# FFN graph edges with a clamped source: from gathered messages to a count per destination

## What was changed

- The sort key gets one more bit, set for edges whose source is clamped or whose destination is padding, so that within the whole list these edges stand behind the others, again in tiles of one destination block each. Blocks are counted twice, once for either kind, by a second set of one-hot masks and a second run of the counting matmuls.
- The fused loop gathers at most 672 tiles (168 groups of four). The tiles behind them, four for each of the 53 trips, 212 in all, are only counted: a one-hot in bf16 of their destinations times a column of ones, added to a count per destination. After the loop the count times the one message of row 6249 is added to the accumulator.
- The trips stay 53. In the first four and the last five trips each slot still holds a gathered group. In the 44 trips between, three slots hold one and the fourth holds only the experts' matmuls.
- The terms of a tile are made by one matmul of 24 columns in place of three of 8 columns, and VectorE adds the three parts.

```diff
-FFN = Graph("ffn", E2, 4, 1, False, 848)
+FFN = Graph("ffn", E2, 4, 1, False, 884)
 assert GNN.pe * 8 == SC and GNN.s * GNN.tp <= SC
 assert FFN.edges == P << FFN.log and FFN.pe == P
 TURNS = FFN.cols // P
-assert FFN.fits % (U * TG) == 0 and GNN.fits == GNN.s
+GATHERED = 672
+LAST_ROW = 64
+assert FFN.fits % TG == 0 and GATHERED % (U * TG) == 0 and GNN.fits == GNN.s
...
+                if g is FFN:
+                    step(dve.tensor_scalar(by_row, withs[g], float(N), None, ALU.is_ge))
+                    step(dve.scalar_tensor_tensor(by_row, ids[g], float(NP), by_row, ALU.is_ge, ALU.max))
+                    step(dve.scalar_tensor_tensor(room[:, 0:c], by_row, 8.0, room[:, 0:c], ALU.mult, ALU.add))
+                    step(dve.tensor_copy(digit, room[:, 0:c]))
+                else:
+                    step(dve.tensor_copy(blk[:, 0:c], room[:, 0:c]))
+                top_k = blk_k if g is GNN else digit.rearrange("p (k c) -> p k c", c=CW)
                 for h in range(TOPS):
-                    dve.tensor_scalar(high[:, :, h, :], blk_k, float(h), None, ALU.is_equal).then_inc(masks_ready, 1)
+                    dve.tensor_scalar(high[:, :, h, :], top_k, float(h), None, ALU.is_equal).then_inc(masks_ready, 1)
...
+                    step(dve.tensor_scalar(by_row, by_row, 27, None, ALU.logical_shift_left))
+                    step(dve.tensor_tensor(room[:, 0:c], room[:, 0:c], by_row, ALU.bitwise_or))
...
                 dve.wait_ge(crossed, gi + 1)
-                n = TOPS * CW
-                step(dve.tensor_tensor(room.bitcast(F32)[0:n, 0:P], ps_cross, r["same"][0:n, :], ALU.mult))
-                step(dve.tensor_reduce(r["counts"][0:n, :], room.bitcast(F32)[0:n, 0:P].rearrange("p (l c) -> p l c", c=CW), AX.X, ALU.add))
-                dve.tensor_tensor(r["apart"][0:n, :].rearrange("p (h l) -> p h l", h=TOPS),
-                                  r["counts"][0:n, :].unsqueeze(1).broadcast_to([n, TOPS, 8]),
-                                  r["group"][0:n, :].unsqueeze(2).broadcast_to([n, TOPS, 8]), ALU.mult).then_inc(apart_ready, 1)
+                if g is FFN:
+                    for h in range(TOPS):
+                        dve.tensor_scalar(high[:, :, h, :], top_k, float(h + 8), None, ALU.is_equal).then_inc(masks_ready, 1)
+                take_apart(ps_cross)
                 dve.wait_ge(counted, gi + 1)
+                if g is FFN:
+                    step(dve.tensor_copy(r["size"][:, 0:NB], ps_count[:, 0:NB]))
+                    dve.wait_ge(crossed, 3)
+                    take_apart(ps_cross_by_row)
+                    dve.wait_ge(counted, 3)
+                    step(dve.tensor_copy(r["size"][:, NB:], ps_count_by_row[:, 0:NB]))
...
+            cross(FFN, 2 * (TOPS + 8), ps_cross)
+            cross(FFN, 2 * (TOPS + 8) + TOPS, ps_cross_by_row)
+            total_of(1, ps_count)
+            total_of(2, ps_count_by_row)
...
+                step(dve.scalar_tensor_tensor(m.fits[:, :], upto[0:1, NB:NB + 1], float(GATHERED), m.fits[:, :], ALU.is_le, ALU.mult))
...
+        k = 0
         for i in range(before):
             for u in range(U):
-                group(i, 0, i, u)
+                group(i, 0, i, u, (k, k // U, k % U))
+                k += 1
         with eng.Fori(1, last // NE) as j:
             for q in range(NE):
                 for u in range(U):
-                    group(j * NE + q, j, q, u)
+                    at = q * (U - 1) + u
+                    group(j * NE + q, j, q, u, (j * (NE * (U - 1)) + U + at, j * (U - 1) + 1 + at // U, at % U) if u < U - 1 else None)
...
-            eng.dma_start(lanes_at[u], m.lanes[g][bass.ds(k * TG, TG), :].unsqueeze(0).broadcast_to([P, TG, P])
-                          ).then_inc(lanes_in[u], 16)
-
+            eng.dma_start(lanes_at[o], m.lanes[g][bass.ds(k * TG, TG), :].unsqueeze(0).broadcast_to([P, TG, P])
+                          ).then_inc(lanes_in[o], 16)
+
+        eng.dma_start(last_row, m.table[g][N - 1:N, :].broadcast_to([P, g.row])).then_inc(last_row_in, 16)
         loop(eng, group)
...
+            eng.tensor_reduce(ps_e[o], ps_parts[o].rearrange("p t (c w) -> p t w c", c=3), AX.X, ALU.add).then_inc(terms_joined, 1)
             eng.wait_ge(gathered[u], arrivals * (16 * TG))
+            eng.wait_ge(terms_joined, k + 1)
             eng.tensor_tensor(z3[o], rows[u][:, :, g.acc + H:], ps_e[o], ALU.mult).then_inc(z_ready, 1)
...
+        def counted_hots(i):
+
+            lanes = lane[:, bass.ds(i * TG + GATHERED, TG)].unsqueeze(2).broadcast_to([P, TG, P])
+            eng.tensor_tensor(counted_hot, lanes_of_block.unsqueeze(1).broadcast_to([P, TG, P]), lanes,
+                              ALU.is_equal).then_inc(hot_ready, 1)
+
+        def add_count(i):
+            word = next_word(eng, i + groups)
+            for t in range(TG):
+                at = count[:, bass.ds(block_of(word, t), 1)]
+                if not isinstance(i, int) or i or t:
+                    eng.wait_ge(count_added, i * TG + t)
+                eng.tensor_tensor(at, at, ps_counted[:, t:t + 1], ALU.add).then_inc(count_added, 1)
+
+        def group(i, j, q, u, at):
+            if at is not None:
+                k, r, o = at
+                word = next_word(eng, k)
+                if is_group(k + 3):
+                    node_one_hots(k + 3, (o + 3) % U, r + 1 + (o + 3) // U)
+                if is_group(k + 1):
+                    messages(k + 1, (o + 1) % U)
+                add(k, word)
+                if u == 0:
+                    add_count(i)
+                if is_group(k + 2):
+                    products(k + 2, (o + 2) % U, r + 1 + (o + 2) // U)
+                if u == 1 and (not isinstance(i, int) or i + 1 < trips):
+                    counted_hots(i + 1)
...
+        step(eng.memset(count, 0.0))
+        step(eng.memset(one, 1.0))
+        counted_hots(0)
...
+        eng.wait_ge(last_row_in, 16)
+        step(eng.tensor_tensor(loops, m.both[:, :, :], last_row[:, g.acc + H:].unsqueeze(1).broadcast_to([P, NB, 2 * H]), ALU.mult))
+        step(eng.tensor_tensor(loops[:, :, 0:H], loops[:, :, 0:H], loops[:, :, H:], ALU.max))
         loop(eng, group)
+        eng.wait_ge(count_added, TG * trips)
+        eng.wait_ge(added, TG * groups)
+        all_of_last = m.slots[:, x.size + U * TG * g.row:][:, 0:NB * g.acc].rearrange("p (b h w) -> p b h w", b=NB, h=H)
+        step(eng.tensor_tensor(loops[:, :, 0:H], loops[:, :, 0:H], count[:, 0:NB].unsqueeze(2).broadcast_to([P, NB, H]), ALU.mult))
+        step(eng.tensor_tensor(all_of_last, loops[:, :, 0:H].unsqueeze(3).broadcast_to([P, NB, H, W]),
+                               last_row[:, 0:g.acc].rearrange("p (h w) -> p h w", h=H).unsqueeze(1).broadcast_to([P, NB, H, W]), ALU.mult))
+        step(eng.tensor_tensor(own, own, all_of_last, ALU.add))
...
-                for c in range(3):
-                    ins = nc.tensor.matmul(ps_e[o][:, t, :], one_hot_t[o][:, t, :],
-                                           m.terms[:, bass.ds(b, 1), c, :].rearrange("p o w -> p (o w)"),
-                                           start=c == 0, stop=c == 2)
+                ins = nc.tensor.matmul(ps_parts[o][:, t, :], one_hot_t[o][:, t, :],
+                                       m.terms[:, bass.ds(b, 1), :, :].rearrange("p o c w -> p (o c w)"), start=True, stop=True)
             ins.then_inc(terms_at_edges, 1)
 
-        def sums(k, u):
+        def sums(k, u, counts, i=None):
+
             eng.wait_ge(messages_ready, k + 1)
             if not isinstance(k, int) or k:
                 eng.wait_ge(added, k * TG)
+            if not isinstance(counts, int) or counts:
+                eng.wait_ge(count_added, counts * TG)
+            if i is not None:
+                eng.wait_ge(hot_ready, i + 1)
+                for t in range(TG):
+                    nc.tensor.matmul(ps_counted[:, t:t + 1], counted_hot[:, t, :], one, start=True, stop=True)
             for t in range(TG):
                 ins = nc.tensor.matmul(ps_sum[:, t, :], one_hot[u % 2][:, t, :], rows[u][:, t, 0:g.acc], start=True, stop=True)
             ins.then_inc(summed, 1)
 
-        def group(i, j, q, u):
-            k = i * U + u
-            word = next_word(eng, i, u)
-            terms(k, u, word)
-            if is_group(k - 2):
-                sums(k - 2, (u - 2) % U)
+        def group(i, j, q, u, at):
+            if at is not None:
+                k, r, o = at
+                terms(k, o, next_word(eng, k))
+                if is_group(k - 2):
+                    sums(k - 2, (o - 2) % U, i + (u == 3), i if u == 2 else None)
```

More of the change, by code:

```diff
@@ L67, in __init__ @@
         self.tp, self.pe, self.j = tp, tp * P, TG // tp
-        most = (edges + NB * (self.pe - 1)) // self.pe if aligned else -(-edges // self.pe) + NB - 1
+        most = (edges + NB * (self.pe - 1)) // self.pe if aligned else -(-edges // self.pe) + 2 * NB - 1
         self.s = -(-most // (U * self.j)) * U * self.j
@@ L339, in sort_and_project @@
```

(140 more changed lines are left out.)

5 lines of the change are left out of this document (2 added, 3 removed).

## What the kernel has to compute

```python
N, D, HEADS, NUM_EXPERTS, N_EDGES = 6250, 256, 4, 4, 131072
h = (x_flat @ W_gat).reshape(M, HEADS, NUM_EXPERTS)
src = concatenate([edge_index[0], arange(M)])      # edge_index is drawn from 0 to 8191, M is 6250
dst = concatenate([edge_index[1], arange(M)])
e = leaky_relu(a_src[src] + a_dst[dst], negative_slope=0.2)
ee = exp(e - segment_max(e, dst)[dst])
alpha = ee / (segment_sum(ee, dst)[dst] + 1e-16)
agg = segment_sum(h[src] * alpha[:, :, None], dst) + b_gat
scores = layernorm(agg).reshape(16 columns -> HEADS, NUM_EXPERTS).mean(over heads)
w = softmax(top2(scores))
out = sum over experts of w[e] * (gelu(x @ W1[e] + b1[e]) @ W2[e] + b2[e])
```

## The kernel as it stood

| what | value |
|---|---|
| time, median of 3 runs | 4050.85 us (4045.24 to 4051.55) |
| the profiled execution | 4042.61 us, span 4040.8 us |
| busy over the span | PE 84%, DVE 66%, PEld 66%, POOL 53%, ACT 38% |
| mean granted TensorE clock | 0.885 |

### Profiler output for the unedited kernel

One profiled execution on the slowest core, in us unless ns is written; L12 is line 12 of the kernel. 1 busy time (PEld: TensorE's weight loads), 2 busy tenths in 40 slices (PEclk: granted clock), 3 DMA queues, 4 the chain that ended last, 5 costly groups with the idle time before them and its releaser, 6 DMA issues. The chain is left out here.

```text
span 4040.8 us, 87134 instructions
## 1 busy us (share of the span) xinstructions
PE 3407.9 (84%) x20840; PEld 2650.4 (66%) x20841; DVE 2675.9 (66%) x6527; ACT 1545.5 (38%) x4391; POOL 2141.8 (53%) x2264
## 2 busy tenths in 40 slices
PE   2977757739999889999999999975699999999984
PEld 2766646627777767777777777765576777777773
DVE  8988888966666766666666666656454554455547
ACT  5433312235555555555555555546111111111103
POOL 0000000027777777777777777750477777777770
PEclk7988879869988998898988989985799999999967
DMA  3110121137777777777777777781233333343338
GB/s 120 60 36 34 34 75 61 42 81 216 218 214 215 224 226 213 215 216 216 217 212 217 219 217 217 216 159 52 42 67 65 66 67 64 65 67 66 65 50 319
DMA packets 343830, 550.20 MB, mean 136 GB/s; under 512 B 73016, under 2 KB 242959, under 8 KB 343552
## 3 DMA queue, kind: packets, MB, share of 16 engines
q1 hardware_dynamic: 220706, 310.36, 25.6%
q0 software_dynamic: 94192, 208.34, 21.7%
q10 hardware_dynamic: 28782, 29.85, 2.6%
HBM read 492.68 MB, written 55.65 MB: 136 GB/s over the span
## 5 line engine op out<-in xcount | busy, mean ns | idle before, releaser
L1606 POOL DMA_INDIRECT slots<-gnn_table,slots x1391 | 1326.5, 954 | 533.9 <-issue 340.5
L1389 POOL DMA_INDIRECT slots<-ffn_table,slots x848 | 801.7, 945 | 418.0 <-issue 235.7
L1782 PE MATMUL bank<-slots 128*128 128x260 f32 x3424 | 985.2, 438 | 1.5 <-DVE slots L1714 1.5
L1661 ACT ACTIVATE slots<-iota_n,weights 128x128 f32<-128x128 f32 x1712 | 546.8, 390 | 786.1 <-PE bank L1782 785.8
L1782 PEld LDWEIGHTS bank<-slots 128*128 128x128 f32 x3424 | 702.9, 216 | 111.0 <-issue 1.9
L1722 DVE TENSOR_TENSOR acc<-acc,bank 128x260 f32 x856 | 361.6, 422 | 314.2 <-PE bank L1782 210.3
L1714 DVE TENSOR_TENSOR slots<-slots,four_banks 128x1040 f32<-128x1040 f32 x428 | 529.3, 1237 | 14.7
L1775 PE MATMUL four_banks<-weights 128*128 128x272 f32 x1926 | 508.9, 401 | 7.1 <-ACT slots L1670 6.6
L1763 PEld LDWEIGHTS four_banks<-terms,slots 128*128 128x128 bf16 x5136 | 252.5, 97 | 358.7 <-issue 283.7
L1763 PE MATMUL four_banks<-terms,slots 128*128 x5136 | 309.3, 170 | 206.7 <-DVE slots L1714 189.8
L1775 PEld LDWEIGHTS four_banks<-weights 128*128 128x128 f32 x1926 | 378.6, 197 | 86.2 <-ACT slots L1670 5.2
(11 more groups left out here) (358 smaller groups left out, 4092.0 us busy)
## 6 DMA issues: line engine op xcount, KB each, us to landing
weights<-gnn_table SPq DMA_DIRECT2D x321, 408.0 KB
slots<-gnn_lanes SPq DMA_DIRECT2D x428, 128.0 KB
slots<-ffn_lanes SPq DMA_DIRECT2D x212, 128.0 KB, 3.0
expert_rows<-slots SPq DMA_DIRECT2D x48, 512.0 KB
slots<-gnn_table,slots POOLq DMA_INDIRECT x1391
wide<-expert_rows SPq DMA_DIRECT2D x8, 2048.0 KB, 14.3
slots<-ffn_table,slots POOLq DMA_INDIRECT x848
weights<-gnn_offsets SPq DMA_DIRECT2D x107, 96.0 KB, 3.8
```

What stands on the lines that cost most here:

```text
L1389: eng.indirect_dma_start(out=rows[u][:, t, :], out_offset=None, in_=m.table[g], in_offset=bass.IndirectOffsetOnAxis(ap=slot_index[u][:, t: ...
L1606: eng.indirect_dma_start(out=rows[u][:, t, :], out_offset=None, in_=m.table[g], in_offset=bass.IndirectOffsetOnAxis(ap=slot_index[u][:, t: ...
L1661: ins = eng.activation(one_hot[u][:, t, :], m.iota_n[:, :], ACT.Square, scale=-1.0, bias=lane[:, bass.ds(k * TG + t, 1)])
L1782: last = nc.tensor.matmul(ps_sum[u % 2][t // g.tp], one_hot[u][:, t, :], rows[u][:, t, 0:g.acc], start=t % g.tp == 0, stop=t % g.tp == g.t ...
```

## Measured

The kernel now needs 0.97% more time.

| | before | after |
|---|---|---|
| time, median of 6 runs | 4049.78 us (4045.24 to 4051.55) | 4091.84 us (4071.59 to 4095.40) |
| ratio to before, 95% interval | | 1.0097 (1.0077 to 1.0118) |
| span of the profiled execution | 4040.8 us | 4090.7 us |
| first and last gather of the FFN loop start at | 2869.18 and 3936.49 us | 2895.34 and 3971.35 us |
| one trip of the loop, mean of 36 | 20.12 us | 20.40 us |

The account below looks back on a forecast made before the run. GpSimd's gathers bound the loop narrowly before, TensorE in 44 trips after; -128 us from shorter trips, +25 for remaining waits and slow clock, +22 added work gave -81 us: 3970 us, between 3930 and 4010 us.

Parts of the forecast that it names:

- GpSimd paced the loop before: Fused loop before the change: GpSimd slightly ahead of TensorE, 1.26 us a gather, 20.2 us a trip of sixteen.
- its own 17.3 us a trip: 44 lightened trips: TensorE becomes the limit, 18.9 - 1.2 - 0.6 + 0.2 = 17.3 us, 2.9 us less each.
- 25 us in all taken back for waits and slow-clock stretches: Fused loop: 25 us of the 128 us gain given up for waits and slow-clock stretches that remain.
- The size of TensorE's work: TensorE's trip: 18.9 us, less 1.2 for one group and 0.6 for term matmuls, plus 0.2 for counting.
- 128 - 25 = 103 us: Fused loop: 128 us gained over 44 trips, less 25 us for remaining waits and slow-clock stretches.
- The added work around the loop, 22 us: Outside the loop's trips: 16 us for masks, full-width operations, second counting and wider block operations, about 6 us around the loop.
- 16 had been estimated: Added path work: seven more masks, some five full-width operations, a second counting and wider block operations, 16 us.
- The way in which it would end slower: Fused loop: groups starve, TensorE waits every trip, 22.2 us a trip, about 4160 us; chance of slower 0.04.
- one slow slot of 9.57 us: TensorE in each trip of the slower case: one slot like that behind a VectorE wait, 4.9 us over usual.
- 0.2 us had been put down: TensorE's trip in the fused loop: the counting adds perhaps 0.2 us.

## Afterwards

### Why the prediction was wrong

The forecast was 3970 us, faster by 81 us; the kernel came out at 4091.84 us, slower by 1%.

1. **That GpSimd paced the loop before: borne out by the rows.** Its gathers stood 1.26 us apart with 25 us of 800 us spent on waits for other engines, and sixteen of them make 20.2 us, where a trip took 20.12 us. No run made the gathers alone fewer. When VectorE's order was changed in the kernel before, where GpSimd still had sixteen gathers a trip, the trip stayed at 20.13 us, which fits.
2. **That TensorE would then run at its own 17.3 us a trip, with 25 us in all taken back for waits and slow-clock stretches: the step that failed.** The trip came to 20.40 us instead of falling by 2.9 us from 20.12 us, because TensorE waited for VectorE in two of its four slots, now and then in a third (88 waits in 39 trips). It stood idle 98.5 us of 800 us in front of the experts' second matmul, about 2.5 us a trip and 110 us in the 44 trips. **The main cause of the result is the place of one VectorE instruction:** the bias of an experts' tile is added behind the sums of a group, and that addition frees the PSUM bank in which TensorE makes a later tile. With the addition moved ahead of the sums and all the rest of the change kept, that idle time was 1.6 us, a trip took 17.55 us and the kernel 3966.96 us.
   How the empty slot brought the wait about is read from the program and the timeline. VectorE works two groups behind TensorE's terms, in program order. With a group in every slot, as before, the addition is done a whole slot ahead of the matmul that needs it, and the trace of before shows only 4 us of 800 us of waits for it, at the weight loads. With the fourth slot empty, a lag of two groups that spans this slot is a lag of three slots. For two tiles of each trip the bias then comes in the very slot in which the bank is wanted: behind the sums, four additions, the joined terms, the products and, in one of the two, the 0.69 us of one-hots to be counted. Between the sums and the experts' second matmul TensorE has only 1.96 us of work, the experts' first matmuls.
   The Trainium skill, Perfetto Trace Analysis, section Per-engine timelines, says that the queues of VectorE, ScalarE and GpSimd are strictly first in, first out. The trace agrees: VectorE idled 1.64 us for the sums while the bias of a tile that TensorE had finished two slots earlier stood behind it.
3. **The size of TensorE's work: nearly right; the match in time partly luck.** With the wait gone, a trip took 17.55 us where 17.3 us had been summed up. The prices taken from rows were good; what was left out was the order in which the engines hand work to each other. That this kernel took 3967 us where 3970 us had been forecast is two misses that nearly cancel: from the first to the last gather the trace was 121 us shorter than the kernel before (the sum had 128 - 25 = 103 us), and ahead of the first and behind the last gather 45 us longer (the sum had 22 us).
4. **The added work around the loop, 22 us: about right for the sort, low for the whole.** In the changed kernel counting and laying out ahead of the sort grew by 17.0 us (16 had been estimated), 5.7 us of that a wait for the second run of counting matmuls. The first gather of the GNN groups came 20.1 us later, the first of the FFN loop 26.2 us later, and 15.0 us were lost behind the last gather: 41 us in all. Two profiles of the same code ahead of the loop put its first gather 5 us apart, so these figures are good to a few microseconds.
5. **The way in which it would end slower: named, but for another cause.** It had three groups in a row starving on four buffers of rows and the new reduction, a wait of TensorE in every trip, and one slow slot of 9.57 us in each, 22.2 us a trip in all. TensorE did wait in every trip, but the trip was 20.40 us and no slow-clock slots appeared: the granted clock was 1.00 from 3000 to 3800 us. GpSimd did wait 232 us of 800 us for the sums, but as a follower: with the bias moved and the four buffers kept, the trip fell by 2.85 us.
6. **Whether the counting itself was too dear:** with the counting left out of the loop, and the bias left in its place, the kernel still took 4040.60 us and a trip 19.17 us, and TensorE still idled 70.3 us of 800 us at the same matmul. So the counting added about 1.2 us a trip where 0.2 us had been put down, and the wait stands without it.
7. **A releaser to distrust.** The wait of 0.82 us in the trip's second slot is put down by the profile to ScalarE's gelu, which ended 0.1 us before. By the program that matmul waits only for gelus of the unit before, long done. Such waits summed to 131.5 us at the weight loads and fell to 1.4 us when nothing but VectorE's order was changed; they were VectorE's.

What stays open: why 15.0 us are lost behind the last gather. From the start of the last gather to the end of the kernel it is 119.4 us in the changed kernel, 118.7 us with the bias moved and 120.0 us without the counting in the loop, against 104.3 us before: neither of the two makes the loss. By the trace of the changed kernel, 10 us more pass until the last sum has been added (21.2 us against 10.9), and the count's multiplication and addition after the loop take 2.8 us. The last 30 us or so of gathers also run otherwise than before. The windows view, before and after:

```profile
3905.00:3935.00 30.00, 26.23 (x161) 21.69 (x159) 14.20 (x57) 1.50 (x7) 22.64 (x24) 0.61 0.22 34
...
3940.00:3970.00 30.00, 18.52 (x96) 15.38 (x95) 13.38 (x57) 1.75 (x7) 22.78 (x24) 0.61 0.86 32
```

The DMA engines are busy 0.86 of the time in place of 0.22, at about the same GB/s. A possible reason, which no run tested: 131,072 x (6250 / 8192)^2 is about 76,300 edges that have to be gathered, by estimate 645 of the 672 tiles with those that a block leaves partly filled. The last 27 or so gathers, 34 us at 1.25 us each, would then hold clamped edges alone, which all read row 6249.

The empty slot was not tried without the joined terms either, which add 0.27 us to VectorE's work in each slot that holds a group.

### What to carry to other kernels

Before crediting the next engine with its own busy time once the pacing engine gets lighter, walk its program in order and ask, for each semaphore, how many slots earlier the releaser runs; slack that was counted in groups shrinks when slots are left empty. In an in-order engine, put the instruction that frees a buffer ahead of the one that waits for fresh work: the same two lines moved were worth 125 us in the changed kernel and nothing in the trip of the kernel before, where GpSimd set the pace. When a stretch gets less work and keeps its length, look first at the groups of instructions whose idle time grew (here to 98.5 us at one line), then at what stands before the releaser in its own queue.

### What the runs showed of the hardware

TensorE's idle time did not cost it its clock here: in the changed kernel it stood idle 99 us of 800 us, in waits at its matmuls of at most 1.5 us each, and the granted clock was 1.00, the higher of its two levels, in each 100 us of that stretch. In the kernel before it was idle only 16 us of the same length and the granted clock was 0.97, with single waits for VectorE of up to 3.0 us; which of these cost the clock was not tried.

Joining three matmuls of 8 columns into one of 24 took the twelve term matmuls of a group from 0.45 us to 0.25 us for four, and four bf16 count matmuls of one column took 0.25 us.
